# Windowed attention: the transposes of the second half of the probabilities placed between the two halves of the query products

### What is the reference?

```python
q = (x @ Wq).reshape(B, nb, WIN, HK, nrep, HD)
k = (x @ Wk).reshape(B, nb, WIN, HK, HD)
v = (x @ Wv).reshape(B, nb, WIN, HK, HD)
scores = jnp.einsum('bnqhrd,bnkhd->bnhrqk', q, kcat) * scale
scores = jnp.where(allowed[None, :, None, None], scores, NEG)
attn = jax.nn.softmax(scores, axis=-1)
out = jnp.einsum('bnhrqk,bnkhd->bnqhrd', attn, vcat)
x = _layernorm(x + out.reshape(B, T, H * HD) @ Wo)
```

### What does the change do?

In every step but the last two of the last group, the transposes of the first half (bank 0) stay where they were, ahead of the scores. Those of the second half (bank 1) are issued between the two halves of the query products. ScalarE's copy of the second half is placed behind the exponentials of the first half of the next step, and VectorE's subtraction of the second half behind the next step's maxima.

```diff
@@ tensor: project_q, transpose_prob take banks=(0, 1); for b in banks @@
             def group(i, first, last):
                 for g in range(KV):
-                    transpose_prob(i, g)
+                    split_turn = not (last and g >= 2)
+                    transpose_prob(i, g, (0,) if split_turn else (0, 1))
                     if g == 3 and not first and not last:
                         transpose_x1(i - 1)
                     if not (last and g == 3):
                         scores(i + (g + 1) // KV, (g + 1) % KV)
-                    if not (last and g >= 2):
-                        project_q(i + (g + 2) // KV, (g + 2) % KV)
+                    if split_turn:
+                        project_q(i + (g + 2) // KV, (g + 2) % KV, (0,))
+                        transpose_prob(i, g, (1,))
+                        project_q(i + (g + 2) // KV, (g + 2) % KV, (1,))
@@ scalar: prob_hi takes banks @@
-                    prob_hi(i, g)
+                    split_turn = not (last and g >= 2)
+                    prob_hi(i, g, (0,) if split_turn else (0, 1))
...
                     for b in range(2):
                         if not (last and g == 3):
                             exps(*nxt, b)
+                        if b == 0 and split_turn:
+                            prob_hi(i, g, (1,))
                         if not (last and g >= 2) and not (first and g == 0):
                             copy_q(*nxt2, b)
@@ vector: prob_lo takes banks @@
-                    prob_lo(i, g)
+                    split_turn = not (last and g >= 2)
+                    prob_lo(i, g, (0,) if split_turn else (0, 1))
                     if not (last and g == 3):
                         maxes(*nxt)
+                    if split_turn:
+                        prob_lo(i, g, (1,))
```

More of the change, by code:

```diff
@@ L574, in _, with project_q @@
         def _(pe):
-            def project_q(i, g):
+            def project_q(i, g, banks=(0, 1)):
                 s = 4 * i + g
@@ L580, in project_q @@
                     pe.wait_ge(w_lo, AT_WQ[g])
-                for b in range(2):
+                for b in banks:
                     if isinstance(s, int) and s == 0:
@@ L655, in scores, with transpose_prob @@
                     last.then_inc(s_done, 1)
-            def transpose_prob(i, g):
+            def transpose_prob(i, g, banks=(0, 1)):
                 s = 4 * i + g
                 po = head_banks(i, g)
-                for b in range(2):
+                for b in banks:
                     pe.wait_ge(prob_ready, 2 * s + b + 1)
@@ L795, in split_for_pool, with prob_hi @@
                     act.activation(out(HI), src, ACT.Copy).then_inc(pool_hi, 1)
-            def prob_hi(i, g):
+            def prob_hi(i, g, banks=(0, 1)):
                 s = 4 * i + g
                 po = head_banks(i, g)
-                for b in range(2):
+                for b in banks:
                     act.wait_ge(pt_done, 2 * s + b + 1)
@@ L967, in stand, with prob_lo @@
                 dve.memset(spare[:, n:n + 1], 0.0)
-            def prob_lo(i, g):
+            def prob_lo(i, g, banks=(0, 1)):
                 s = 4 * i + g
                 po = head_banks(i, g)
-                for b in range(2):
+                for b in banks:
                     dve.wait_ge(pt_hi, 2 * s + b + 1)
```

### What does the profiler show before the change?

How to read it: one execution, slowest core, us unless ns; L and a number is a source line. 1 busy time by engine, 2 the same in 40 slices (tenths; PEclk the granted TensorE clock), 3 DMA queues, 4 the chain that set the end, 5 groups by cost and what they waited for, 6 DMA issues and landing times.

```text
span 1164.5 us, 24092 instructions
## 1 busy us (share of the span) xinstructions
PE 1150.8 (99%) x8292; PEld 1078.0 (93%) x8292; DVE 859.1 (74%) x2601; ACT 625.0 (54%) x1794; POOL 67.1 (6%) x81
## 2 busy tenths in 40 slices
PE   9999999999999999999999999999999999999996
PEld 8999999999999999999999999888888888888885
DVE  6786676676766766866766788777887787878776
ACT  7766665665656656566656577534333333333332
POOL 3000000000000000000000002310000001000000
PEclk9999999999999999999999999999999999999999
DMA  7040101001001001000010001502020221202001
GB/s 227 19 157 10 36 1 35 27 9 36 27 9 36 27 9 36 17 19 31 5 36 27 9 27 44 137 1 73 22 73 19 73 65 45 72 18 73 19 19 37
DMA packets 38480, 48.33 MB, mean 42 GB/s; under 512 B 2472, under 2 KB 27752, under 8 KB 38440
## 3 DMA queue, kind: packets, MB, share of 16 engines
q1 hardware_dynamic: 38440, 47.83, 13.3%
HBM read 34.15 MB, written 12.88 MB: 40 GB/s over the span
## 4 chain that ended last, share of the span: by engine, by line
PE 93%; DVE 3%; ACT 2%; issue 1%; DMA 0%; POOL 0%; SPq 0%; POOLq 0%; DVEq 0%; ACTq 0%
PE bank L97 76%; PE bank L652 9%; PE bank L670 5%; PE bank L720 1%; ACT attn_prob L817 1%; PE bank L712 1%; PE bank L1273 1%; PE bank L1274 1%; DMA raw<-wk 0%; DVE raw L1697 0%; DVE raw L1717 0%; DVE wo_area L1664 0%; DVE attn_neg_s L990 0%; DVE raw L1707 0%; DVE attn_o_sb L963 0%
## 5 line engine op out<-in xcount | busy, mean ns | idle before, releaser
L817 ACT ACTIVATE attn_prob<-attn_neg_s,attn_neg_max 128x128 f32<-128x128 f32 x512 | 198.8, 390 | 105.4 <-DVE attn_neg_max L990 105.4
L97 PE MATMUL bank<-x1t_in,split_area 128*128 128x256 f32 x1908 | 243.0, 282 | 1.0 <-DVE split_area L963 0.9
L97 PEld LDWEIGHTS bank<-x1t_in,split_area 128*128 128x128 f32 x1908 | 230.1, 188 | 1.5 <-DVE split_area L963 1.1
L97 PE MATMUL bank<-wo_area,attn_o_sb 128*128 128x256 f32 x1536 | 187.3, 278 | 0.0
L97 PEld LDWEIGHTS bank<-wo_area,attn_o_sb 128*128 128x128 f32 x1536 | 180.3, 188 | 0.2
L963 DVE TENSOR_TENSOR turned<-bank,turned 128x512 fp32r<-128x512 f32 x128 | 82.5, 685 | 96.6 <-ACT turned L803 96.2
L1597 ACT ACTIVATE wo_area<-raw 128x512 fp32r<-128x512 f32 (+2 forms) x97 | 60.8, 628 | 157.8 <-DVE raw L1717 93.6
L97 PE MATMUL bank<-wo_area,split_area 128*128 128x512 f32 x552 | 142.4, 392 | 0.7 <-DVE wo_area L1664 0.6
L803 ACT ACTIVATE turned<-bank 128x512 fp32r<-128x512 f32 x128 | 69.8, 595 | 127.7 <-PE bank L670 127.7
L652 PE MATMUL bank<-attn_kt,attn_q_sb 128*128 128x128 f32 x1024 | 124.8, 275 | 0.0
L97 PEld LDWEIGHTS bank<-wo_area,split_area 128*128 128x128 f32 x552 | 101.1, 188 | 21.1 <-DVE wo_area L1664 1.5
(11 more groups left out here) (180 smaller groups left out, 1657.9 us busy)
## 6 DMA issues: line engine op xcount, KB each, us to landing
attn_xt_raw<-x_t SPq DMA_DIRECT2D x16, 256.0 KB, 2.6
attn_x_res<-x SPq DMA_DIRECT2D x16, 256.0 KB, 2.8
x_dram<-x_cur SPq DMA_DIRECT2D x16, 256.0 KB, 3.0
x1t_dram<-x1t_cur SPq DMA_DIRECT2D x16, 256.0 KB, 2.1
x1t_in<-x1t_dram SPq DMA_DIRECT2D x8, 512.0 KB, 6.6
ffn_x_res<-x_dram SPq DMA_DIRECT2D x8, 512.0 KB, 4.2
out<-ffn_summed SPq DMA_DIRECT2D x7, 512.0 KB, 2.9
raw<-wo SPq DMA_DIRECT2D x4, 512.0 KB, 4.9
```

Source lines behind the costliest of these rows:

```text
L97: last = eng.matmul(out, stationary(a, c), moving(b, c), start=start and m == 0, stop=stop and m == n - 1, skip_group_check=True)
L817: last = act.activation(out, src, ACT.Exp, bias=neg_max[:, n:n + 1], scale=-1.0, accum_out=row_sum[:, n:n + 1])
```

### How long did it take before?

| what | value |
|---|---|
| median of 3 runs | 1166.64 us (1166.48 to 1167.72) |
| the profiled execution | 1166.4 us, its span 1164.5 us |
| TensorE matmuls busy | 1150.8 us, 99% |
| VectorE busy | 859.1 us, 74% |
| ScalarE busy | 625.0 us, 54% |
| chain that ended last | 93% TensorE, 3% VectorE, 2% ScalarE |

### Did it help?

Run time went up by 0.94%.

| what | before | after |
|---|---|---|
| median | 1166.68 us (4 runs) | 1177.55 us (4 runs, 1177.45 to 1177.75) |
| ratio to before | | 1.0094, interval 1.0081 to 1.0106 |
| span of the profiled execution | 1164.5 us | 1175.7 us |
| TensorE matmuls busy | 1150.8 us | 1155.4 us |
| VectorE, ScalarE busy | 859.1, 625.0 us | 858.6, 624.7 us |

What follows compares the result with a forecast made beforehand. The prediction took TensorE to bound the kernel where the change acts. It added about 1 us for switches and 1 for stalls to 1166.6, giving 1168.5 us, range 1164.5 to 1178.

Steps and rivals of the forecast that it cites:

- the likeliest case: Whole kernel: a time within 0.2% of before, chance 0.45, with 1168.5 us as the forecast.
- The two costs that the prediction priced: In the attention steps: extra matmul switches, 0 to 2.5 us, and a wait at the second head output, 0 to 4 us.
- the tail: Upwards, unpriced: VectorE idles before the late subtraction, and its 1.9 us of statistics in g == 1 may slip a step.
- The bound: Attention groups: TensorE, busy 1150.8 of 1164.5 us, is held up by nothing, so the change has no waits to take away.
- The switches: TensorE, 62 steps: two more switches between 128-column and 256-column matmuls, 0 to 0.04 us a step, 0 to 2.5 us in all.
- the stall: Second head output of g == 2: TensorE waits for VectorE's late subtraction, 0 to 0.3 us in 15 groups, 0 to 4 us.
- The rival for faster: Scores 0.43 us earlier shorten hidden TensorE stalls, 0.05 us in each of 62 steps, 1163.5 us; faster by over 0.2%: 0.13.

### Why was the prediction right, and where it was not?

The prediction forecast 1168.5 us with a range of 1164.5 to 1178, with slower much likelier than faster. The measured time, 1177.55 us, lies in the range, 0.45 us below its upper edge. The direction was argued rightly, but the likeliest case was 9 us off, and it was to change almost nothing. The two costs that the prediction priced, at the top of their ranges (2.5 and 4 us), would have ended at 1173.1 us. The measured time is inside the range only by the tail that was added without a price, so that it fits is partly luck.

- **The bound was right.** The prediction said that TensorE bounds the attention, that nothing holds it up, and that the change could therefore take away no wait. In the trace of after no step is shorter in the steady part: 9.65, 12.54 and 13.75 us against 9.64, 12.49 and 13.75.
- **The switches cost nothing.** The prediction gave the two more switches in each step, between 128-column transposes and 256-column products, 0 to 2.5 us. The 24 query matmuls took 2.91 us. With four transposes in the middle both together took 3.35 us, the four transposes' own 0.44 us more:

```profile
305.90:309.25 3.35, 3.35 (x32) 3.35 (x30) 1.92 (x18) 2.57 (x11) 0.00 (x0) 1.00 0.00 0
```

  With only the steps g == 0, 2 and 3 of the 14 middle groups split, the kernel took 1166.97 us beside 1166.36 of before.
- **The step that failed is the stall: "0 to 0.3 us in 15 groups, 0 to 4 us", placed at the second head output of g == 2.** The prediction expected TensorE to wait there for VectorE's late subtraction of the second half. VectorE does come late there, and the copy came behind four exponentials as forecast, but the margin was just enough:

```profile
319.21 0.69 DVE L969 TENSOR_TENSOR turned<-bank,turned 128x512 fp32r<-128x512 f32 x1 [1.43 <-ACT turned L806]
...
319.31 1.61 PE L97 MATMUL bank<-turned,attn_v_sb 128*128 128x256 f32 x12
```

  The subtraction ends at 319.90 and the second head output is due at 319.31 plus 0.72, at 320.03. Over the 12 middle groups the head outputs of g == 2 take 1.47 us in the mean, before 1.43, so this stall cost 0.04 us a group, 0.5 us in 12. It came in full only in two steps in which VectorE also subtracts a part of a weight before the maxima, the step g == 0 of the second group and g == 2 of the group before the last:

```profile
70.25 0.97 PE L97 MATMUL bank<-turned,attn_v_sb 128*128 128x256 f32 x6 [0.62 <-DVE turned L969]
...
688.98 0.98 PE L97 MATMUL bank<-turned,attn_v_sb 128*128 128x256 f32 x6 [0.61 <-DVE turned L969]
```

  The main stall is another one, at the first transposes of g == 2, and it comes from the step g == 1. These transposes wait for VectorE to have read the previous head output out of the same bank, a semaphore that the forecast did not follow:

```profile
313.56 0.68 DVE L969 TENSOR_TENSOR attn_o_sb<-bank,attn_o_sb 128x512 fp32r<-128x512 f32 x1
...
313.79 0.63 PE L670 MATMUL bank<-ident,attn_prob 128*128 128x128 f32 x4 [0.21 <-DVE attn_o_sb L969]
```

  The prediction had named the cause in passing (VectorE idles before the late subtraction, its 1.9 us of statistics may slip), and gave it a place in the tail, not in the sum. It measured 0.40 us a group. With the 0.07 us of g == 2 that makes 5.6 us in 12 groups.
- **The ends were left out.** Of the 11.2 us between the spans 2.1 lie in the first two groups, 1.1 in the group before the last and the beginning of the last, and 2.4 behind. There VectorE and ScalarE also carry the splits of the weights. By the starts of the steps, these lost most:

| step | before | after | with g == 1 put back |
|---|---|---|---|
| first group, g == 0 | 7.43 | 8.25 | 8.25 |
| first group, g == 1 | 9.91 | 10.48 | 10.09 |
| second group, g == 0 | 9.74 | 10.49 | 10.50 |
| group before the last, g == 1 | 9.65 | 10.32 | 9.64 |
| group before the last, g == 2 | 12.90 | 13.35 | 13.04 |

  In the first step VectorE idles 1.55 us before the late subtraction, a weight's subtraction of 1.21 us follows, and the next transposes wait 0.52 us for the probabilities. In the second group's g == 0 it is the stall of 0.62 us shown above.
- **The rival for faster failed.** The prediction's way to end faster was that earlier scores might shorten stalls of TensorE that are too short for the list of waits. The scores did start 0.43 us earlier in each step and the maxima 0.59 us, but TensorE had no hidden stall that this could shorten.

The main cause of the 10.9 us is the new order on VectorE and ScalarE in the step that also carries the norm's statistics. Put behind the maxima, the second subtraction holds VectorE idle for 1.43 us, all that is queued behind it slips, and the bank of the head output comes free 1.02 us later. With that step alone put back to the old order the kernel took 1167.77 us. With the whole change kept and only the statistics moved into the idle time it took 1170.34 us. With TensorE's order alone put back it took 1183.26 us, so the other two engines' orders are enough to cause the loss.

What stays open: no run has the old order in the first group alone, and none has TensorE's new order without the other two. With only the steps g == 0, 2 and 3 of the middle groups split, the first step took 7.44 us again, but the second group's g == 0 still took 10.10 us (before 9.74). The first step itself began between 19.0 and 20.6 us in the six traces, so a difference of about 1 us between whole spans says little about a single step.

### What carries over to other kernels?

Where an in-order engine gets an instruction moved behind others, ask what waits behind it while it waits for its operand, and follow every semaphore of that later work, those that free a buffer too. Find the step of a repeated pattern that carries extra work on that engine: the slack of the other steps (0.0 us lost in g == 0 and g == 3 here) says nothing of it. When a bound engine loses time, compare the starts of the same step in both traces, as a list of waits can show half of the loss or less (0.21 of 0.40 us here).

### What did the runs show of the hardware?

In the last group VectorE's normalising of the layer norm starts 0.82 us later than before, counted from the start of the step g == 2, and GpSimd's subtraction of a weight 0.30 us earlier. The two now meet, and TensorE waits 1.50 us for what VectorE does behind it. This instruction of VectorE (L1073, 128x256) took 0.40 us elsewhere. With the change one of the two here took 2.71 us. In the list of the instructions that write `x_cur` near the end, after and then before (least, median and greatest duration in ns, starts):

```profile
L1073 DVE TENSOR_SCALAR x_cur<-attn_summed,attn_mean_var,attn_rstd x2: 402/1558/2714, 729.7 to 732.3; 128x256 f32<-128x256 f32 x2
```

```profile
L1067 DVE TENSOR_SCALAR x_cur<-attn_summed,attn_mean_var,attn_rstd x4: 404/408/415, 720.0 to 743.8; 128x256 f32<-128x256 f32 x4
```

The timeline of after shows what it met:

```profile
729.37 2.90 POOL L568 TENSOR_TENSOR split_area<-raw,split_area 128x1280 fp32r<-128x1280 f32 x1 [1.64 <-ACT split_area L798]
729.70 3.04 DVE L1073 TENSOR_SCALAR x_cur<-attn_summed,attn_mean_var,attn_rstd 128x256 f32<-128x256 f32 x2
...
733.84 1.68 PE L97 MATMUL bank<-turned,attn_v_sb 128*128 128x256 f32 x12 [1.50 <-DVE turned L969]
```

GpSimd's instruction ran from 729.37 to 732.27, and VectorE's, started 0.33 us behind it, lasted until shortly after it ended. Before, VectorE had finished its two at 720.74, and GpSimd began at 720.80. With the statistics moved ahead of the second subtraction, VectorE was again ahead (723.97 to 724.70, GpSimd from 724.75), each took 0.41 us, and the wait of 1.50 us didn't come. The Trainium skill ("SBUF — State Buffer", Who interferes with whom) states that the two engines share a pair of ports as an exclusive lock, which `tensor_scalar` can take in its two-port modes, and that whichever starts first blocks the other for its whole instruction. The durations of this trace agree with such a block, 2.71 us against 0.40. That VectorE's instruction was in a two-port mode, no run here shows.
